# Softmax reciprocals on VectorE in place of ScalarE logarithms and an exponential

## What was changed

ScalarE's `denominator` is gone: the sums no longer pass through two `Ln` from PSUM and one `Exp` with scale -1. VectorE waits for the slot's last product with the values itself and takes two reciprocals, each of 64 partitions by 512 elements, from PSUM to SBUF, and then multiplies as before. The tile `lnS` is replaced by a placeholder of the same size, so all addresses stay.

```diff
@@ scalar_program
-        def denominator(slot):
-
-            e.wait_ge(p_pv, slot // 4 * NST + S0[slot % 4 + 1])
-            if slot >= 1:
-                e.wait_ge(a_rl, slot)
-            e.activation(lnS[0:64, :], pa[slot % 2][64:128, 0:512], AF.Ln).then_inc(a_lnl, 1)
-            e.activation(lnS[64:128, :], pa[slot % 2][0:64, 512:1024], AF.Ln).then_inc(a_lnl, 1)
-            e.wait_ge(a_lnl, 2 * slot + 2)
-            if slot >= 1:
-                e.wait_ge(v_y, 2 * slot)
-            e.activation(rden[:, :], lnS[:, :], AF.Exp, scale=-1.0).then_inc(a_rl, 1)
-
@@
-            if k == 1 and n > 1:
-                denominator(4 * j + s - 1)
@@
-        denominator(4 * NPAIR - 1)
@@ vector_program
         def weighted(slot):
             j, s = slot // 4, slot % 4
-            e.wait_ge(a_rl, slot + 1)
+            e.wait_ge(p_pv, j * NST + S0[s + 1])
+            e.reciprocal(rden[0:64, :], pa[slot % 2][64:128, 0:512])
+            step(e.reciprocal(rden[64:128, :], pa[slot % 2][0:64, 512:1024]))
             for hh in range(2):
                 e.tensor_tensor(y_sb[hh * 64:(hh + 1) * 64, j * TOK + s * 512:j * TOK + (s + 1) * 512],
                                 pa[slot % 2][hh * 64:(hh + 1) * 64, hh * 512:(hh + 1) * 512],
```

More of the change, by code:

```diff
@@ L210, in build_nc @@
     oL = (cur[0] + 63) // 64 * 64
-    lnS = place("lnS", [128, 512], F32)
+    place("spare", [128, 512], F32)
     rden = place("rden", [128, 512], F32)
@@ L300, in build_nc @@
     a_exp = sem("a_exp")
-    a_lnl = sem("a_lnl")
-    a_rl = sem("a_rl")
     a_rstd = sem("a_rstd")
```

## The computation

```python
x = _layernorm(x + attn(x))        # x: (4, 4096, 1024) f32; 16 heads of 64
x = _layernorm(x + moe(x))         # 8 experts, top 2, hidden 2816

def attn(x):                       # causal
    attn = jnp.einsum('bhqd,bhkd->bhqk', Q, K) * scale
    attn = jnp.where(causal, attn, -inf)
    probs = jax.nn.softmax(attn, axis=-1)
    y = jnp.einsum('bhqk,bhkd->bhqd', probs, V)
    return y.transpose(0, 2, 1, 3).reshape(Bx, Sx, Dm) @ W_O.T
```

## Where the time went without the edit

| | before |
|---|---|
| time, median of 3 (us) | 2910.25 (2908.6 to 2930.83) |
| the profiled execution's span on its slowest core (us) | 2932.3 (cores 2843.3 to 2932.3) |
| PE busy (us) | 2376.1, 81% |
| ACT busy (us) | 892.9, 30% |
| DVE busy (us) | 727.2, 25% |
| chain that ended last | PE 69%, issue 10%, ACT 6%, DVE 3% |

### Profiler output for the unedited kernel

One profiled execution on the slowest core, in us unless ns is written; L12 is line 12 of the kernel. 1 busy time (PEld: TensorE's weight loads), 2 busy tenths in 40 slices (PEclk: granted clock), 3 DMA queues, 4 the chain that ended last, 5 costly groups with the idle time before them and its releaser, 6 DMA issues.

```text
span 2932.3 us, 39217 instructions; the slowest of 8 cores (2843.3 to 2932.3 us)
## 1 busy us (share of the span) xinstructions
PE 2376.1 (81%) x12778; PEld 1161.6 (40%) x12778; DVE 727.2 (25%) x1441; ACT 892.9 (30%) x1198; POOL 899.6 (31%) x1041
## 2 busy tenths in 40 slices
PE   6889886786988897059999999999997788777730
PEld 4333332322332345024444444444445555555510
DVE  4333231322322444211212112112111111111123
ACT  0576774655678662001101101001011000001124
POOL 2223131222201000543424325225234444445221
PEclk9999997988999897579999999999999988989865
DMA  9999999999942221397859669569688999999568
GB/s 163 198 113 109 114 108 110 106 114 110 109 55 52 87 87 44 146 227 186 193 143 218 160 152 231 144 168 211 143 184 196 210 219 225 216 234 212 133 206 267
DMA packets 147516, 462.17 MB, mean 158 GB/s; under 512 B 18432, under 2 KB 42368, under 8 KB 143104
## 3 DMA queue, kind: packets, MB, share of 16 engines
q0 software_dynamic: 100432, 377.19, 70.4%
q1 hardware_dynamic: 46896, 82.49, 8.5%
HBM read 608.67 MB, written 136.84 MB: 254 GB/s over the span
## 4 chain that ended last, share of the span: by engine, by line
PE 69%; issue 10%; another core or an unknown queue 8%; ACT 6%; DVE 3%; DMA 3%; ACTq 0%; DVEq 0%; POOL 0%; SPq 0%; POOLq 0%
PE pa L527 15%; PE sc L512 14%; PE sc L506 13%; PE pa L372 7%; PE pa L450 6%; PE sc L430 5%; PE pa L382 4%; ACT pt L578 4%; PE pa L417 2%; DMA xr<-xres 2%; PE pa L390 1%; PE pa L407 1%; DMA blkb<-blk 1%; ACT lnS L547 1%
## 5 line engine op out<-in xcount | busy, mean ns | idle before, releaser
L578 ACT ACTIVATE pt<-sc,bnd 128x1024 bf16<-128x1024 f32 (+1 forms) x576 | 588.2, 1065 | 322.9 <-PE sc L430 317.9
L602 ACT ACTIVATE sil<-sc 128x512 f32<-128x512 f32 (+1 forms) x330 | 163.1, 498 | 1336.7 <-PE sc L506 1003.4
L506 PE MATMUL sc<-xt,gu 128*128 128x512 bf16 (+1 forms) x2640 | 516.2, 341 | 60.7 <-issue 34.8
L512 PE MATMUL sc<-xt,gu 128*128 128x512 bf16 (+1 forms) x2640 | 521.1, 341 | 54.5 <-issue 28.6
L527 PE MATMUL pa<-wd,hid 128*128 128x512 bf16 x2024 | 443.8, 380 | 12.8 <-issue 12.8
L890 DVE TENSOR_TENSOR hid<-sil,sc 128x512 bf16<-128x512 f32 (+1 forms) x330 | 185.1, 562 | 845.4 <-PE sc L512 366.8
L512 PEld LDWEIGHTS sc<-xt,gu 128*128 128x128 bf16 x2640 | 266.3, 102 | 256.7 <-issue 68.2
L506 PEld LDWEIGHTS sc<-xt,gu 128*128 128x128 bf16 x2640 | 264.5, 102 | 256.7 <-issue 73.6
L450 PE MATMUL pa<-pt,vv 128*128 128x512 bf16 (+3 forms) x1280 | 350.4, 365 | 7.9 <-DVE pt L735 3.6
L1015 POOL DMA_INDIRECT wd<-wdnb,widxs x180 | 172.6, 959 | 446.0 <-PE pa L527 341.3
L527 PEld LDWEIGHTS pa<-wd,hid 128*128 128x128 bf16 x2024 | 198.3, 98 | 254.5 <-issue 21.1
(11 more groups left out here) (158 smaller groups left out, 1270.3 us busy)
## 6 DMA issues: line engine op xcount, KB each, us to landing
wgub<-wgu POOLq DMA_DIRECT2D x96, 512.0 KB, 57.9
wdnb<-wdn POOLq DMA_DIRECT2D x96, 256.0 KB, 60.0
ys<-ev SPq DMA_DIRECT2D x46, 512.0 KB
xs<-zt SPq DMA_DIRECT2D x1, 11776.0 KB, 245.3
xrow<-xs SPq DMA_DIRECT2D x46, 256.0 KB
xsb<-xw POOLq DMA_DIRECT2D x8, 1024.0 KB, 37.4
xot<-xo SPq DMA_DIRECT2D x16, 512.0 KB, 3.7
xres<-xh SPq DMA_DIRECT2D x16, 512.0 KB, 2.8
```

The costliest lines, as they stand in the source:

```text
L506: m = e.matmul(pb[g % 2][:, 0:n], gu[g % RG][:, dc * 128:(dc + 1) * 128], x[:, dc * n:(dc + 1) * n], start=(dc == 0), stop=(dc == 7))
L512: m = e.matmul(pb[2 + g % 2][:, 0:n], gu[g % RG][:, D + dc * 128:D + (dc + 1) * 128], x[:, dc * n:(dc + 1) * n], start=(dc == 0), stop=(dc ...
L578: e.activation(pt[n % 3].rearrange("p (h q) -> p h q", h=2)[:, :, 0:w], sc[n % 2].rearrange("p (h q) -> p h q", h=2)[:, :, 0:w], AF.Exp, s ...
L602: e.activation(sil[g % 2][:, 0:nn], pb[g % 2][:, 0:nn], AF.Silu).then_inc(a_sil, 1)
```

## Expected

TensorE's order was taken as the bound, its first unit in each slot waiting for VectorE's reciprocals and products. +161, about +10 and some +7 us, less some 60 us of wqkb waits, gave +118 us: 3028 us, between 2965 and 3078.

## Timing with the edit

Change in run time: +2.9%.

| | before | after |
|---|---|---|
| time, median of 4 (us) | 2920.54 | 2998.66 |
| ratio of the times | 1 | 1.0294, 95% interval 1.0217 to 1.0371 |
| the profiled execution's span on its slowest core (us) | 2932.3 | 2995.1 |
| start of attention's last product into `y_sb`, all cores (us) | 1092.7 to 1112.9 | 1177.7 to 1180.7 |
| VectorE busy (us) | 727.2 | 941.9 |

In some executions the cores of one die are disturbed and the time is longer; the two medians above hold one such execution each, while the ratios and the times of the experiments leave them out. The ratio makes 2.94% of about 2910 us, some 86 us. Attention's last product starts 80 us later by the medians of the cores (1098.1 to 1178.5), so nearly all of the loss arises in attention.

The account below looks back on a forecast made before the run.

Parts of the forecast that it names:

- The bound at a slot's start: ScalarE and TensorE alternate on score tiles, TensorE's order sets the end; the first projection unit needs the slot's weighted rows.
- ScalarE's 1.89 us: Two logarithms and an exponential at each slot's start; without them TensorE would reach the first projection unit about 1.9 us sooner.
- The price of a reciprocal: Each 512-element reciprocal on VectorE, ahead of the two products: 3.4 to 4.4 us, summed with 4.1 us.
- The lower estimate: Reciprocal on VectorE at 6.4 ns an element, with the product's fixed part of some 150 ns: 3.4 us each.
- the higher one: Reciprocal on VectorE at 8.3 ns an element, if its fixed part is 120 ns: 4.4 us each.
- The moment at which the sums are complete: At a slot's start, before the change: first projection unit starts at 607.50, 4.6 us after the sums are complete.
- 161 + 10 + 7 = 178 us: Slot starts: +161 us over 31 slots, about 10 us for masks in eight short slots, some 7 us for the last.
- What comes back from the wqkb waits: TensorE's three waits for wqkb, 60.5 us in all, are hidden by slower pairs of heads; some 60 us come back.
- The way to the other side: Reciprocal at the product's rate, 0.7 us; about 1.9 us saved in 32 slots, a third lost: 2872 us; faster by over 1%: 0.13.

Follow-up runs that it names:

- banks freed first: Changed kernel with sums and numerators copied to SBUF, banks released by their own semaphore, then one reciprocal and one product: 2915.1 us, ratio to before 1.0024.
- the cheap instruction: Changed kernel with each reciprocal replaced by a multiply-add of the same shape, operands, waits and place: 2892.8 us, ratio to before 0.9946.

## Afterwards

### Why the prediction held, and the terms that were off

The change replaced two logarithms and an exponential on ScalarE (1.89 us at each slot's start) by two reciprocals on VectorE, and made the kernel 2.94% slower (2.17% to 3.71%), about 86 us. The main cause: each reciprocal takes 3.36 us, two of them run one after the other before the products that free the PSUM banks, and TensorE's first projection unit in the next slot waits for those banks. Its waits for the products rose from 5 to 173 us. With a 0.68 us multiply-add in the place of each reciprocal (the inversion left out) and nothing else changed, they were 5.7 us and the kernel ran at 0.9946 of before.

**The bound at a slot's start** was named rightly. The forecast held that TensorE's order sets the end, and that the unit needs the weighted rows of the slot before. With the banks freed by four copies ahead of one reciprocal for both heads, VectorE worked 6.8 us a slot, and yet TensorE's waits for the products were 16 us and attention ended as early as in the kernel before. Most of that came from the single reciprocal: with it alone, behind the same banks, attention ended 17 us later than in the kernel before, where the changed kernel ends it 80 us later.

**ScalarE's 1.89 us** did come off the path, as forecast: TensorE's waits for the exponential fell from 77 to 19 us.

**The price of a reciprocal was mis-sized.** From one row of 16 elements (253 ns) the forecast gave 3.4 to 4.4 us and summed with 4.1; the trace has 3.36. The two points, 16 and 512 elements, give 6.25 ns an element ((3353 - 253)/496) and 153 ns fixed. The lower estimate, with the fixed part of the product beside it, was right to 2%; the higher one took 120 ns, which no neighbouring row showed. For two reciprocals that is 1.5 us a slot too much.

The Trainium skill (VectorE: DVE Perf Modes, First, the fixed hardware budget) says that Reciprocal runs an iterative divide with a repeat count of 8. Read as 8 cycles for each element, at the 0.96 GHz that the same page gives for the engine under Specifications, that would be an estimate of 4.4 us for 512; the measured 6.25 ns would be 6 such cycles, and the measurement decides.

**The moment at which the sums are complete was misread.** The forecast took the start of the logarithm for it, and so put the unit of the kernel before 4.6 us behind the sums. The last product of values had ended 1.1 us earlier; ScalarE was at an exponential until then. The unit stood 5.7 us behind the sums, and the forecast's own terms would have given 4.1 us later instead of 5.2 us. Measured were 3.0 us in that slot, from 5.69 to 8.70. With GpSimd's staging of expert weights thinned to 2 of 5 steps, no wait for the weight load wqkb was left with or without the change; between these two kernels it was 2.7 us on the mean of 24 slots. In six slots that start a pair of heads it was 4.9 us, since VectorE starts its reciprocals 2.2 us after the sums, behind masks; that is 13 us more in all, forecast at 10. The last slot took 4.7 us, forecast at 7. Together these 31 slots cost some 100 us, where the forecast had 161 + 10 + 7 = 178 us.

**Two terms were put at nothing.** At the start of the last pair no projection stands in the slot, but TensorE waited 7.8 us for a mask behind the reciprocals. And the projections of keys, queries and values ran slower with the longer stall before them: 290.0 us busy in place of 271.1 us between the same two kernels, 19 us more.

**What comes back from the wqkb waits** was forecast as 60 us, from the one core shown. All of it came back, as said: no core waits for wqkb after the change. The other cores had less, and the range is 42 to 63 us with a median of 49. With the staging issued in 2 of 5 steps in place of 1 of 2, those waits were gone without the change too, and then the change moved the end of attention by 129 us in place of 80 us. With the measured terms the sum is 100 + 8 + 19 - 49 = +78 us, beside 80 us at attention's end and about 86 us of time. The forecast's +118 us came as near as it did because the terms left out made up for part of what was too much at the slots' starts; that part is luck.

**The way to the other side**, a reciprocal at the product's rate, did not happen; but its price can be checked. The forecast said 2872 us, a saving of 38 us (its own terms, 32 times 1.9 us less a third, give 41). The multiply-add saved 0.5% (0.1% to 1.0%), about 16 us, and ended attention 26 us earlier. Far more than a third was lost to the weight load: wqkb waits rose from 49 to 107 us by the medians of the cores, as much as the waits for the exponential fell (58 us). What was left on core 1, where attention ended 32 us earlier, fits TensorE's own work, busy 32 us less in attention (848.5 to 816.8). That the load's queue does not speed up with TensorE is the likely reason, and was not measured by itself.

### What to carry to other kernels

Price a VectorE reciprocal on a large tile from its own rows, and put both halves on all 128 partitions before it: its time goes by the elements of a partition, not by how many partitions are used. When a slow instruction reads PSUM that others wait for, copying first and releasing the banks takes the waits away; here that was worth 15 us on top of the single reciprocal, since another wait took their place. Time an event from the instruction that makes it true and not from the first that uses it: the 1.1 us between the two went wrong here. Before adding up a saving or a loss over many repeats, look for a wait on a queue that runs at its own rate: it hides a loss until it is used up, and swallows a saving from the start. The largest gain measured here is of that kind: the kernel before with its weight staging issued in 2 of 5 steps took 2863.6 and 2875.5 us, beside 2915.4 us.

### What the runs showed of the hardware

One reciprocal takes as long on 128 partitions as on 64 and from SBUF as from PSUM: 3353 ns for 128x512 from SBUF, 3359 and 3350 ns for 64x512 from PSUM.

A stall at the slot's start costs twice, by TensorE's clock. The windows over eight matmuls of the first unit: after, core 7; before, core 1; banks freed first, core 1 (window, length, then busy of PE, PEld, DVE, ACT, POOL with counts, PEclk, DMA share, GB/s):

```profile
635.63:639.20 3.57, 3.57 (x9) 1.32 (x10) 0.00 (x0) 0.00 (x0) 0.00 (x0) 0.50 1.33 147
```

```profile
607.50:610.94 3.44, 3.44 (x10) 1.23 (x10) 0.00 (x0) 1.42 (x2) 0.48 (x1) 0.54 1.19 124
```

```profile
590.72:592.61 1.89, 1.89 (x9) 0.88 (x10) 1.89 (x1) 1.43 (x2) 0.48 (x1) 1.00 0.85 87
```

After 5.07 us of idle the unit ran at a granted clock of 0.50 (1.2 GHz) and took 3.57 us. With no wait before it, it ran at 1.00 (2.4 GHz) and took 1.89 us. In the kernel before this unit ran at 0.54, mostly at the lower level too, after the 2.08 us of idle that its ScalarE work caused, so in this slot the change adds only 0.13 us. In others it adds more: over attention the 672 key and query matmuls were busy 178.8 us before, 192.2 us after, 167.5 us with the banks freed first and 169.1 us with the cheap instruction. The Trainium skill (TensorE: Matmul & The Clock Gate, Part 1: The HAM clock gate) says that the default state is throttled and activity releases the throttle; these rows agree.
